# Biases and residual copies of a quantised transformer block: GpSimd additions replaced by TensorE passes and DMA copies, second norm's statistics moved

## What was changed

The bias of `wo1`, `wo2` and `down` is added in PSUM by one more TensorE pass per job: `pick` has ones in rows 0 and 32 and zeros elsewhere, and `bias2` holds the bias rounded to fp32r in row 0 and the remainder in row 32. GpSimd's three additions per group are gone; `xr` is used as loaded, and `xb2` and `xb3` are filled by DMA copies of `xa` and `x2`, issued by SyncE in steps 5 and 11. The statistics of the second norm are taken in step 13 (VectorE) and its deviation in step 14 (GpSimd) of the iteration before, and ScalarE applies them in step 0 instead of 2.

```diff
--- before.py
+++ after.py
@@ -178,6 +178,8 @@
         out_scale = sb("out_scale", [P, 2], F32)
         score_scale = sb("score_scale", [P, 2], F32)
         bias_row = sb("bias_row", [P, 3, D], F32)
+        bias2 = sb("bias2", [P, 3, D], F32R)
+        pick = sb("pick", [P, P], F32R)
         v1_bias = sb("v1_bias", [P, D], F32)
         qk_bias = sb("qk_bias", [P, 3, C], F32)
         ff_bias = sb("ff_bias", [P, 2 * FB], F32)
@@ -241,8 +243,7 @@
         norm_x = [sem(f"norm_x{s}") for s in (1, 2, 3)]
         qk_cast = [sem(f"qk_cast{s}") for s in (1, 2)]
         v_cast = [sem(f"v_cast{s}") for s in (1, 2)]
-        xb1_done = sem("xb1_done"); xb2_done = sem("xb2_done")
-        xb3_done = sem("xb3_done")
+        xb2_in = sem("xb2_in"); xb3_in = sem("xb3_in")
         w2_in = sem("w2_in")
 
 
@@ -383,8 +384,28 @@
                         sp.dma_start(xin[:, :, :], of_group(x_v, i + 1)).then_inc(x_in, 16)
                     if t == 3 and it.has(-3):
                         store(it, i - 3, 0)
+                    if t == 5 and it.has(-1):
+
+                        for b in range(NL):
+                            wait(sp, emptied[b], used_before(it, b))
+                            sp.sem_inc(sp_waited, 1)
+                        if it.has(-2):
+                            wait_emptied(sp, it, "wo2", 2)
+                            sp.sem_inc(sp_waited, 1)
+                            wait_emptied(sp, it, "wo2", 3)
+                            sp.sem_inc(sp_waited, 1)
+                        sp.dma_start(xb2[:, :, :], xa[:, :, :]).then_inc(xb2_in, 16)
                     if t == 8 and it.has(-3):
                         store(it, i - 3, 1)
+                    if t == 11 and it.has(-2):
+
+                        wait_emptied(sp, it, "wo2", 2)
+                        sp.sem_inc(sp_waited, 1)
+                        wait_emptied(sp, it, "wo2", 3)
+                        sp.sem_inc(sp_waited, 1)
+                        sp.wait_ge(out_done, (i - 2) * 32 + 16)
+                        sp.sem_inc(sp_waited, 1)
+                        sp.dma_start(xb3[:, :, :], x2[:, :, :]).then_inc(xb3_in, 16)
                     if t == 10 and it.has(0):
 
                         wait(sp, job_done, it.job("ln1T", 1) + 1 if it.has(1) else it.job("ctxT", 1) + 1)
@@ -467,8 +488,9 @@
             def whole_job(it, kind, arg, h, w, blocks):
 
                 dst = L[it.bank(kind, arg)][:, 0:D]
+                pe.matmul(dst, pick[:, :], bias2[:, ("wo1", "wo2", "down").index(kind), :], start=True, stop=False)
                 for c in range(blocks):
-                    last = pe.matmul(dst, h(c), w(c), start=c == 0, stop=c == blocks - 1)
+                    last = pe.matmul(dst, h(c), w(c), start=False, stop=c == blocks - 1)
                 last.then_inc(job_done, 1)
 
             hq, hf = (hq_hi, hq_lo), (hf_hi, hf_lo)
@@ -652,7 +674,7 @@
 
             def layer_norms(it, t):
                 i = it.i
-                if t == 2 and it.has(-1):
+                if t == 0 and it.has(-1):
                     ln_norm(1, h2, xa, i - 1)
                 if t == 5 and it.has(-2):
                     ln_norm(2, h3, x2, i - 2)
@@ -704,6 +726,11 @@
             dve.wait_ge(const_done, done[0])
             dve.tensor_copy(bias_wide, ln_b[:, 0, :].unsqueeze(2).to_broadcast([P, C, P])).then_inc(par_done, 1)
             chain(dve.reciprocal(inv_delta[:, :], delta[:, :]))
+            chain(dve.memset(pick[:, :].bitcast(F32), 0.0))
+            for p in (0, 32):
+                chain(dve.tensor_scalar(pick[p:p + 1, :], ln_g[p:p + 1, 0, 0:1].to_broadcast([1, P]), 0.0, 1.0, ALU.mult, ALU.add))
+            chain(dve.tensor_copy(bias2[:, :, :], bias_row[:, :, :]))
+            chain(dve.tensor_tensor(bias2[32:33, :, :], bias_row[32:33, :, :], bias2[32:33, :, :].bitcast(F32), ALU.subtract))
             for n, (stg, d) in enumerate(((0, 0), (0, 1), (0, 2), (1, 4))):
                 chain(dve.tensor_scalar(row_scale[:, n, :], ln_g[:, stg, :], inv_delta[:, d:d + 1], None, ALU.mult))
             for n, d in ((4, 5), (5, 6)):
@@ -854,15 +881,15 @@
                 elif kind == "wo1":
                     dve.wait_ge(job_done, it.job(kind, arg) + 1)
 
-                    dve.wait_ge(xb1_done, g + 1)
+                    dve.wait_ge(xr_in, (g + 1) * 16)
                     if arg == 0 and it.has(-1):
-                        dve.wait_ge(xb2_done, i)
+                        dve.wait_ge(xb2_in, i * 16)
                     dve.tensor_tensor(xa[:, arg, :], L[bank][:, 0:D], xr[:, arg, :], ALU.add).then_inc(emptied[bank], 1)
                 elif kind == "wo2":
                     dve.wait_ge(job_done, it.job(kind, arg) + 1)
-                    dve.wait_ge(xb2_done, g + 1)
+                    dve.wait_ge(xb2_in, (g + 1) * 16)
                     if arg == 0 and it.has(-2):
-                        dve.wait_ge(xb3_done, i - 1)
+                        dve.wait_ge(xb3_in, (i - 1) * 16)
                     dve.tensor_tensor(x2[:, arg, :], L[bank][:, 0:D], xb2[:, arg, :], ALU.add).then_inc(emptied[bank], 1)
                 elif kind == "up":
                     dve.wait_ge(job_done, it.job(kind, arg) + 1)
@@ -873,7 +900,7 @@
                                              in1=gelu[:, arg % 4, :], op0=ALU.add, op1=ALU.mult).then_inc(emptied[bank], 1)
                 elif kind == "down":
                     dve.wait_ge(job_done, it.job(kind, arg) + 1)
-                    dve.wait_ge(xb3_done, g + 1)
+                    dve.wait_ge(xb3_in, (g + 1) * 16)
                     dve.tensor_tensor(xb3[:, arg, :], L[bank][:, 0:D], xb3[:, arg, :], ALU.add).then_inc(emptied[bank], 1)
 
             def v_casts(it, st, arg, other):
@@ -918,9 +945,11 @@
 
             def layer_norms(it, t):
                 i = it.i
-                if t == 0 and it.has(-1):
-                    wait_all_before(dve, it)
-                    ln_stats(it, 1, xa, i - 1)
+                if t == 13 and it.has(0):
+                    for s in {it.bank("wo1", s): s for s in range(GS)}.values():
+                        wait_emptied(dve, it, "wo1", s)
+                        dve.sem_inc(dve_waited, 1)
+                    ln_stats(it, 1, xa, i)
                 if t == 3 and it.has(-2):
                     wait_x2(dve, it)
                     ln_stats(it, 2, x2, i - 2)
@@ -1000,36 +1029,18 @@
                 pool.wait_ge(eps_done[st], 2 * g + 2)
                 pool.tensor_tensor(offset[:, st, :], neg_mean[:, st, :], rstd[:, st, :], ALU.mult).then_inc(rstd_done[st], 1)
 
-            def with_bias(dst, src, n):
-                return pool.tensor_tensor(dst[:, :, :], src[:, :, :], bias_row[:, n, :].unsqueeze(1).to_broadcast([P, GS, D]),
-                                          ALU.add)
-
             def body(it):
                 i = it.i
                 for t in range(STEPS):
                     b1, t1 = it.back(t - 1)
                     if b1.has_duo(t1):
                         normalise(b1, t1)
-                    if t == 1 and it.has(-1):
-                        ln_rstd(it, 1, i - 1)
+                    if t == 14 and it.has(0):
+                        ln_rstd(it, 1, i)
                     if t == 4 and it.has(-2):
                         ln_rstd(it, 2, i - 2)
-                    if t == 4 and it.has(-1):
-
-                        wait_all_before(pool, it)
-                        if it.has(-2):
-                            wait_x2(pool, it)
-                        with_bias(xb2, xa, 1).then_inc(xb2_done, 1)
                     if t == 5 and it.has(1):
                         ln_rstd(it, 0, i + 1)
-                    if t == 12 and it.has(-2):
-
-                        wait_x2(pool, it)
-                        pool.wait_ge(out_done, (i - 2) * 32 + 16)
-                        with_bias(xb3, x2, 2).then_inc(xb3_done, 1)
-                    if t == 15 and it.has(1):
-                        pool.wait_ge(xr_in, (i + 2) * 16)
-                        with_bias(xr, xr, 0).then_inc(xb1_done, 1)
 
             run(pool, body)
```

## The computation

```python
def _ln(x, g, b):
    mu = jnp.mean(x, -1, keepdims=True)
    var = jnp.var(x, -1, keepdims=True)
    return (x - mu) * jax.lax.rsqrt(var + EPS) * g + b

def _attn(x, ctx, wq, wk, wv, wo, bo, dq, dk, dv, dw):
    ...
    sim = jnp.einsum('bhid,bhjd->bhij', _fq(q, dq, 128.0, 8), _fq(k, dk, 128.0, 8)) * SCALE
    attn = jax.nn.softmax(sim, axis=-1)
    out = jnp.einsum('bhij,bhjd->bhid', _fq(attn, dw, 0.0, 8), _fq(v, dv, 128.0, 8))
    out = out.transpose(0, 2, 1, 3).reshape(b, n, D)
    return out @ wo + bo

h1 = _ln(x, ln1_g, ln1_b)
x = _attn(h1, h1, a1_wq, a1_wk, a1_wv, a1_wo, a1_bo, d_q1, d_k1, d_v1, d_w1) + x
h2 = _ln(x, ln2_g, ln2_b)
x = _attn(h2, context, a2_wq, a2_wk, a2_wv, a2_wo, a2_bo, d_q2, d_k2, d_v2, d_w2) + x
h3 = _ln(x, ln3_g, ln3_b)
hg = h3 @ ff_w1 + ff_b1
a, g = jnp.split(hg, 2, axis=-1)
x = a * jax.nn.gelu(g, approximate=False) @ ff_w2 + ff_b2 + x
```

## Baseline

| | before |
|---|---|
| median of 3 runs | 3011.2 us (3009.65 to 3015.01) |
| profiled execution, its own time | 3008.86 us |
| its span | 3007.0 us |
| TensorE matmul busy | 2616.7 us (87%) |
| TensorE weight load busy | 1959.6 us (65%) |
| VectorE busy | 2101.9 us (70%) |
| ScalarE busy | 2194.1 us (73%) |
| GpSimd busy | 2247.3 us (75%) |
| granted TensorE clock, mean | 0.961 |

### Its profile

One profiled execution on the slowest core, in us unless ns is written; L12 is line 12 of the kernel. 1 busy time (PEld: TensorE's weight loads), 2 busy tenths in 40 slices (PEclk: granted clock), 3 DMA queues, 4 the chain that ended last, 5 costly groups with the idle time before them and its releaser, 6 DMA issues.

```text
span 3007.0 us, 65750 instructions
## 1 busy us (share of the span) xinstructions
PE 2616.7 (87%) x16476; PEld 1959.6 (65%) x16476; DVE 2101.9 (70%) x4384; ACT 2194.1 (73%) x8062; POOL 2247.3 (75%) x4582
## 2 busy tenths in 40 slices
PE   4668888889888989989888988898998888998888
PEld 3446666666666666766666666666666666666666
DVE  3677777777777777777777777777777777777652
ACT  2477877777777777777777777777778777777752
POOL 1687787877787877778787778787777878777741
PEclk9679999999999999999999999999999999999999
DMA  3232333333333333333333333233333333333311
GB/s 104 50 77 60 78 71 67 74 78 71 67 77 67 74 71 75 65 76 71 67 73 78 69 70 78 60 78 71 73 69 77 69 69 71 79 71 69 64 36 28
DMA packets 617875, 209.88 MB, mean 70 GB/s; under 512 B 548304, under 2 KB 617296, under 8 KB 617296
## 3 DMA queue, kind: packets, MB, share of 16 engines
q1 hardware_dynamic: 612272, 206.65, 32.0%
q10 hardware_dynamic: 5280, 0.41, 0.2%
HBM read 55.99 MB, written 16.78 MB: 24 GB/s over the span
## 4 chain that ended last, share of the span: by engine, by line
PE 38%; ACT 15%; POOL 14%; issue 13%; DVE 11%; DMA 8%; DVEq 1%; ACTq 0%; POOLq 0%; SPq 0%
PE L L450 18%; POOL pn L985 12%; PE L L471 11%; ACT ex L614 9%; DMA pt<-pn 7%; PE L L442 4%; ACT L614 3%; DVE negmax L775 2%; PE S L531 2%; PE O L547 2%; ACT h L649 2%; DVE total L799 1%; DVE bn L903 1%; POOL rstd L999 1%; DVE v L842 1%
## 5 line engine op out<-in xcount | busy, mean ns | idle before, releaser
L985 POOL TENSOR_SCALAR pn<-ex,inv_total,inv_delta 128x128 uint8<-128x128 f32 x4096 | 1856.8, 471 | 608.7 <-DVE inv_total L807 594.8
L614 ACT ACTIVATE ex<-S,shift 128x128 f32<-128x128 f32 x4096 | 1306.3, 396 | 413.1 <-POOL pn L985 391.1
L775 DVE TENSOR_REDUCE negmax<-S 128x8 f32<-128x1024 f32 x512 | 616.3, 1204 | 269.2 <-PE S L531 264.1
L614 ACT ACTIVATION_READ_ACCUMULATOR ex<-S,shift 128x1 f32 x2432 | 566.5, 233 | 13.1 <-issue 13.1
L471 PE MATMUL L<-w,y 128*128 128x256 f32 x2048 | 480.9, 389 | 3.4 <-DVE xb L877 1.7
L471 PEld LDWEIGHTS L<-w,y 128*128 128x128 f32 x2048 | 397.0, 198 | 58.5 <-DVE xb L877 3.1
L450 PE MATMUL L<-hf_hi,w_hi 128*128 128x512 f32 x1024 | 434.0, 424 | 0.8 <-DVE y L872 0.8
L450 PE MATMUL L<-hf_lo,w_hi 128*128 128x512 f32 x1024 | 405.5, 396 | 0.0
L450 PE MATMUL L<-hf_hi,w_lo 128*128 128x512 f32 x1024 | 404.7, 395 | 0.0
L531 PE MATMUL S<-km,qb 32*128 32x256 bf16 x2048 | 210.1, 283 | 161.1 <-ACT ex L614 140.8
L547 PE MATMUL O<-pt,vp 128*32 128x128 f16 x4096 | 219.2, 229 | 134.4 <-DMA pt<-pn 129.2
(11 more groups left out here) (106 smaller groups left out, 4228.6 us busy)
## 6 DMA issues: line engine op xcount, KB each, us to landing
xin<-in_x SPq DMA_DIRECT2D x32, 512.0 KB, 3.7
xr<-in_x SPq DMA_DIRECT2D x32, 512.0 KB, 3.7
xin<-in_ctx SPq DMA_DIRECT2D x32, 512.0 KB, 3.7
out<-xb SPq DMA_DIRECT2D x64, 256.0 KB, 2.2
pt<-pn SPq DMA_TRANSPOSE x512, 3.0
y<-in_ff_w SPq DMA_DIRECT2D x2, 1024.0 KB, 10.3
w<-in_ff_w SPq DMA_DIRECT2D x1, 1024.0 KB, 18.3
ex<-in_a_wq SPq DMA_DIRECT2D x1, 256.0 KB, 3.9
```

The costliest lines, as they stand in the source:

```text
L614: last = act.activation(ex[:, r, h * P:(h + 1) * P], S[:, 2 * r + q, (h % 4) * P:(h % 4 + 1) * P], ACT.Exp, bias=shift[:, r, h:h + 1], sca ...
L775: dve.tensor_reduce(negmax[:, r, :], heads(S[:, 2 * r:2 * r + 2, :].rearrange("p a n -> p (a n)")), AX.X, ALU.max, negate=True).then_inc(m ...
L985: last = pool.tensor_scalar(low[:, h, :, 0], ex[:, r, h * P:(h + 1) * P], inv_total[:, r, h:h + 1], inv_delta[:, 4 * att + 3:4 * att + 4], ...
```

## A guess before measuring

TensorE, busy 87% of the span, was expected soon to become the limit. Gains less passes and copies net about 1.6 us a group, 50 us over 31 groups, less 3 for set-up: 2964 us, range 2910 to 3020.

## Measured

Run time went up by 3.0%.

The changed kernel takes 3102.16 us (median of 4 runs, 3094.85 to 3104.46), the kernel before beside it 3010.43 us: a ratio of 1.0295, with a 95% interval of 1.0275 to 1.0314. It is slower by 3%, where 47 us less were forecast. The profiled executions span 3098.8 us after and 3007.0 us before.

What follows compares the result with a forecast made beforehand.

Steps and rivals of the forecast that it cites:

- the added set-up: Set-up ahead of the loop: expected to grow by some 3 us, taken off the gain of 50 us.
- About 4.1 us of statistics and deviation leave the path in steps 0 and 1: Turn of a group: VectorE's statistics (2.16 us) and GpSimd's deviation (1.97 us) leave the chain; 60% to 75% comes back.
- GpSimd's additions: Three bias additions on GpSimd, 2.4 us a group, lie beside the chain; removing them counts 0.2 us at most.
- Steps 13 and 14 have room: Steps taking the moved norm work: GpSimd waited some 2 us in each, with the chain on ScalarE and TensorE.
- A pass costs 0.135 us: Twelve added TensorE passes a group: 1.62/12 = 0.135 us each, 1.6 us a group, some 1.2 us on the path.
- The copy of step 5 may land late: Strongest way to slower (slower: 0.17): VectorE stalls at xa by 2 us a group, all passes count; 3040 us.

## Afterwards

### Why the prediction was wrong

**The main cause.** The change is slower because the set-up code that it adds moved VectorE's loop by 18 instructions in its program, to a place from which VectorE waits for code twice at each jump back instead of once. The second pause, 2.05 us, comes five instructions behind the branch, with the data ready: the addition that ends the `down` job started 1.5 to 3.2 us after the job's end, 58 us in all over 27 jumps. TensorE waited for that addition, 27.0 us in all against 1.7 before. With twelve idle instructions added to VectorE's set-up and the loop untouched, both pauses went, the addition started 0.13 us after its job, and the changed kernel took 3040.15 us, 1.0060 of the time before instead of 1.0295. And the kernel before, with its loop put where the changed one has it and nothing else, took 3126.3 us, 1.0332 of its time. That the pauses are for code is seen in the instruction queue: 301 packets in each of the three kernels that pause, 166 to 169 in the five with the loop further on. So the placement accounts for 2.3 of the 3.0 per cent (for 1.9, if the kernel before is rid of its one pause too, which took it to 0.9959). The forecast counted the added set-up at some 3 us, once. It had no term for where the loop's code comes to lie, and that left-out term is about half of the 138 us by which the forecast missed. The other half is a gain that did not come; the part of it that is shown lies in step 13, as told below.

Where a page bears on it: in "Runtime: NRT & Kernel Launch", section "Instruction fetch mechanics", the Trainium skill says that code is taken in blocks of 256 instructions, that prefetch is sequential, and that a taken branch whose target isn't in the two blocks at hand must fetch the target's block first. By that rule the pause behind the branch belongs to the place of the loop's first instruction and not to what it does, and the traces agree: 2.79 us with the loop at one place, 0.16 us with the same loop 12 instructions later. That the second pause, of 2.05 us, belongs to the place too is shown by the runs.

**About 4.1 us of statistics and deviation leave the path in steps 0 and 1, and 2.4 to 3.1 us come back.** Steps 0 to 8 did become 2.2 us a group shorter (51.5 to 49.3 us), with the added passes in them. The size was near, but the move by itself did not bring it. It took both halves of the change: with the norm alone moved, these steps stayed at 51.5 us, and with the passes and copies alone they grew to 53.2 us. A sum of separate terms could not show that. With the norm alone moved, GpSimd had 22% of the chain that ended last, against 14% before and 10% in the changed kernel with its loop 12 instructions later. So GpSimd's additions, counted at 0.2 us at most, seem to be the next limit once the statistics are gone; apart from the passes and copies this was not tried.

**Steps 13 and 14 have room, since GpSimd waited and the chain lay on ScalarE and TensorE.** Of the terms that the forecast did add up, this is the one that failed. GpSimd's room says nothing of VectorE, which does the statistics. In step 13 VectorE goes from the last gated product to the row sum, the maximum and the casts of the keys, and the next scores wait for those casts. The statistics stand in that line: step 13 grew from 6.04 to 8.24 us, and TensorE's wait for the casts from 16.0 to 81.4 us (0.5 to 2.6 us a time). The move alone shows it too (76.9 us), the passes and copies alone don't (16.3 us). So what the early steps gained, step 13 gave back, and of the 47 us forecast as gain nothing was left even with the code well placed (1.0060).

**A pass costs 0.135 us, 1.6 us a group, of which 1.2 us count.** Passes and copies alone cost 0.85% by the kernel before, about 26 us or 0.8 us a group, with GpSimd's relief in it. The size of a pass was too small: TensorE's busy time grew by 70 us for 384 passes, 0.18 us each or 2.2 us a group, and from the start of a pass to that of the next matmul the median is 0.22 us. The 0.135 us was read from passes of another job; the jobs that got the bias passes take 3.62/16 = 0.226 us a pass in the kernel before. How much of this counts in the time is not shown: with the passes left out of the changed kernel (its loop again 12 instructions later) the time rose from 1.0060 to 1.0234, while the granted clock fell from 0.963 to 0.934.

**The copy of step 5 may land late, and VectorE stall by 2 us a group: 3040 us.** The copy was late by just that, 65.6 us in 30 waits, but only where the norm had moved too. With the code well placed this wait is still there (70.1 us) and the kernel takes 1.0060, so it is not what made most of the 3%. What it costs by itself was not tried.

**What stays open.** Against the kernel before with its own loop well placed (0.9959), the move alone costs 2.5%, passes and copies alone 1.3%, and both together 1.0%. They don't add up, and the time at the lower clock differs from kernel to kernel (224 us with both, 2 x 0.042 x 3085.6 = 259 us with the move alone). The shift of the changed kernel's loop also raised the granted clock, from 0.954 to 0.963. How much of each difference is waiting and how much the clock is not settled.

### What to carry to other kernels

Ahead of a forecast for a kernel with a hardware loop, read the first instructions behind the branch on every engine. An edit that only lengthens the set-up can move the loop's head, and here that was worth 2.3%, more than the edit itself: try the same loop with a few idle instructions ahead of it before judging a change. When work is moved into an engine's idle time, the engine that does it must be the one that is idle, and nothing that others wait for may stand behind it in its order. Where the view puts a wait down to an instruction, although the job whose result is needed ended well before the wait did, the engine may have waited for something that the view does not list, as for code here.

### What was not expected of the hardware

- The same loop took 2.3% less with its first instruction 12 instructions later (1.0295 and 1.0060), and 3.3% more with it 18 later in the kernel before (1.0332). A third place (30 later) gave 0.9959.
- The pause of 2.70 us behind the branch in the kernel before cost only 12 us in all, since TensorE's job covered it. The second pause (2.05 us in the changed kernel, 3.08 us in the kernel before with its loop moved there) has no such cover: in the turn shown the job ended at 1581.51 us and the addition started at 1584.06 us.
- A longer pause on VectorE came with a lower TensorE clock: with the loop of the kernel before moved by 18 instructions, TensorE idled for some 2 us a turn behind it, and the clock went to the lower level 6 to 8 us behind the branch in 20 of 27 turns, 99 us in all, where the kernel before has none. 27 pauses of 3.08 us are 83 us; the loss was about 102 us (86 to 115 by the interval).
- Taking 384 TensorE passes away made the shifted kernel slower, 1.0234 against 1.0060, with the clock at 0.934 against 0.963.
